# Gated linear attention with feed-forward: the other chunk's product in halves, and three feed-forward weights first

**Profiler page.** The page is one execution under the profiler, slowest core; times in us unless marked ns, Lnnn a source line. Parts: engine busy times, 40 slices in busy tenths (PEclk is TensorE's granted clock), DMA queues, the critical chain, the costliest instruction groups (busy, mean ns, idle before and its releaser), DMA issues.

```text
span 1060.5 us, 14275 instructions
## 1 busy us (share of the span) xinstructions
PE 1027.9 (97%) x4678; PEld 805.9 (76%) x4678; DVE 759.2 (72%) x1352; ACT 705.5 (67%) x1374; POOL 215.2 (20%) x132
## 2 busy tenths in 40 slices
PE   5889999999999999999999999999999898999998
PEld 3667777787777777777777787777777567888786
DVE  5767887887788778878887887788777975334322
ACT  3457877877788788878877877788777645233300
POOL 2212221211222221112221211222223520000000
PEclk9999999999999999999999999999999999999999
DMA  8442411220131013101401220131022303111011
GB/s 313 139 145 62 132 26 40 79 79 20 40 119 40 20 40 119 40 22 62 131 22 40 79 79 20 40 119 40 20 100 60 100 21 129 60 40 60 20 40 40
DMA packets 37947, 74.09 MB, mean 70 GB/s; under 512 B 3264, under 2 KB 19936, under 8 KB 35616
## 3 DMA queue, kind: packets, MB, share of 16 engines
q1 hardware_dynamic: 37056, 73.30, 21.5%
q10 hardware_dynamic: 864, 0.43, 0.1%
HBM read 69.38 MB, written 2.24 MB: 68 GB/s over the span
## 4 chain that ended last, share of the span: by engine, by line
PE 92%; DVE 3%; ACT 2%; issue 1%; DMA 1%; POOL 0%; SPq 0%; DVEq 0%; ACTq 0%; POOLq 0%
PE ps_q_gt L69 15%; PE ps_q_gt L71 15%; PE ps_q_gt L70 15%; PE ps_ss_o L69 6%; PE ps_ss_o L71 6%; PE ps_ss_o L70 6%; PE ps_s_y L799 5%; PE ps_kv_x L71 3%; PE ps_kv_x L70 3%; PE ps_kv_x L69 3%; PE ps_s_y L808 2%; PE ps_kv_x L822 2%; PE ps_s_y L69 2%; PE ps_s_y L71 2%; PE ps_s_y L70 2%; PE ps_ss_o L830 1%
## 5 line engine op out<-in xcount | busy, mean ns | idle before, releaser
L1867 POOL TENSOR_TENSOR q_sin<-q_sin,cst 128x512 f32<-128x512 f32 x64 | 89.4, 1397 | 300.8 <-ACT q_sin L1002 300.8
L69 PE MATMUL ps_q_gt<-hT_hi,wq_hi 128*128 128x512 f32 x256 | 125.2, 489 | 1.2 <-DVE q_cos L1388 1.2
L1855 POOL TENSOR_TENSOR dec<-dec,future 128x1024 f32<-128x1024 f32 x31 | 74.3, 2397 | 248.1 <-ACT expg L1021 248.1
L1583 DVE TENSOR_TENSOR prob<-ps_s_y,dec 128x512 f32<-128x512 f32 x63 | 43.5, 691 | 85.2 <-PE ps_s_y L799 84.5
L69 PE MATMUL ps_ss_o<-wo_hi,z_hi 128*128 128x512 f32 x260 | 102.5, 394 | 1.6 <-DVE z_lo L64 1.6
L69 PE MATMUL ps_q_gt<-hT_hi,wg_hi 128*128 128x512 f32 x256 | 103.3, 404 | 0.0
L71 PE MATMUL ps_ss_o<-wo_hi,z_lo 128*128 128x512 f32 x260 | 101.6, 391 | 0.0
L70 PE MATMUL ps_ss_o<-wo_lo,z_hi 128*128 128x512 f32 x260 | 101.5, 390 | 0.0
L71 PE MATMUL ps_q_gt<-hT_hi,wq_lo 128*128 128x512 f32 x256 | 100.7, 393 | 0.0
L71 PE MATMUL ps_q_gt<-hT_hi,wg_lo 128*128 128x512 f32 x256 | 100.6, 393 | 0.0
L70 PE MATMUL ps_q_gt<-hT_lo,wg_hi 128*128 128x512 f32 x256 | 100.5, 393 | 0.0
(11 more groups left out here) (274 smaller groups left out, 2617.2 us busy)
## 6 DMA issues: line engine op xcount, KB each, us to landing
dec<-gT_dram SPq DMA_DIRECT2D x32, 512.0 KB, 5.7
raw_q<-wq_in SPq DMA_DIRECT2D x32, 256.0 KB, 2.7
raw_g<-wg_in SPq DMA_DIRECT2D x32, 256.0 KB, 2.9
raw_o<-wo_in SPq DMA_DIRECT2D x8, 1024.0 KB, 7.1
raw_pair<-wkv_in SPq DMA_DIRECT2D x8, 512.0 KB, 4.6
raw_pair<-wgu_in SPq DMA_DIRECT2D x7, 512.0 KB, 3.3
raw_gu<-wgu_in SPq DMA_DIRECT2D x6, 512.0 KB, 3.3
x<-x_in SPq DMA_DIRECT2D x2, 1024.0 KB, 10.2
```

What stands on the lines that cost most here:

```text
L69: pe.matmul(out, w_hi, x_hi, start=first, stop=False)
L1583: nc.vector.tensor_tensor(prob[:], ps_s.rearrange("p (h i) -> p h i", h=GRP), dec[:, tile // 2 % 2, :, tile % 2], ALU.mult).then_inc(prob_ ...
L1855: nc.gpsimd.tensor_tensor(cells, cells, future[:].unsqueeze(1).broadcast_to([P, GRP * CPB, CHUNK]), ALU.add).then_inc(mask_done, 1)
L1867: nc.gpsimd.tensor_tensor(q2, q2, sinT, ALU.mult).then_inc(qsin_done, 1)
```

**Starting point.**

| what | value |
|---|---|
| time, median of 3 runs | 1062.1 us (1061.17 to 1062.36) |
| profiled execution, its own time | 1062.45 us |
| its span | 1060.5 us |
| PE busy | 1027.9 us, 97% |
| DVE busy | 759.2 us, 72% |
| ACT busy | 705.5 us, 67% |
| POOL busy | 215.2 us, 20% |
| PE share of the chain that ended last | 92% |
| DMA engines' mean rate | 70 GB/s |

**Computes.**

```python
h = _layernorm(x) * (1 + ca) + sa
q, k = rope(h @ Wq.T), rope(h @ Wk.T); v = h @ Wv.T
G = cumsum(dt * A)                                   # within a chunk
y_intra = einsum('bhnij,bhnjd->bhnid', (q k^T) * decay, v * dt)
y_inter = (q * exp(G)) @ state                       # state of the chunk before
y = rmsnorm(y_intra + y_inter) * gnorm_w * silu(h @ Wg.T)
x = x + ga * (y @ Wo.T)
h = _layernorm(x) * (1 + cb) + sb
x = x + gb * ((silu(h @ w_gate.T) * (h @ w_up.T)) @ w_down.T)
```

**Change tried.** The c = 1 product of values and `cross` is made of halves: ScalarE writes `cross_hi`, VectorE writes `cross_lo` over `cross`, and TensorE makes three products. Tiles 5 and 7 of the last group keep the whole product. `v` in whole precision is now copied only for the tail. Small tiles are merged (`gnorm_eps`) or laid over `cross_hi` (`gate_mag`, `gate_T`, `sel`). FIRST_W goes from 2 to 3; the third feed-forward tile uses the one-step Silu in place of exp, cap, log, exp and multiply, and the split of weight 3 and the layer norm steps around it change places.

```diff
-FIRST_W = 2
+FIRST_W = 3
...
-        gnorm = sb("gnorm", [P, 1])
+        gnorm_eps = sb("gnorm_eps", [P, 2])
...
-        v = sb("v", [P, 2, D])
+        v = sb("v", [P, D])
...
-        cross = sb("cross", [P, GRP, CHUNK])
+        cross, cross_hi = sb("cross", [P, GRP, CHUNK]), sb("cross_hi", [P, GRP, CHUNK], F32R)
+        cross_lo = over("cross_lo", [P, GRP, CHUNK], F32R, place["cross"])
...
-        eps_col = sb("eps_col", [P, 1])
...
-        sel = sb("sel", [P, C_END - C_SEL])
-        gate_mag, gate_T = (sb(n, [P, 2, B, KT]) for n in ("gate_mag", "gate_T"))
+        gate_mag, gate_T = (over(n, [P, 2, B, KT], F32, place["cross_hi"] + i * 8 * B * KT)
+                            for i, n in enumerate(("gate_mag", "gate_T")))
+        sel = over("sel", [P, C_END - C_SEL], F32, place["cross_hi"] + 16 * B * KT)
...
-            def y_product(g, t):
+            def y_product(g, t, whole_cross=False):
...
-                if c == 1:
+                if whole_cross:
                     pe.wait_ge(cross_done, g * 4 + (b + 1))
-                    nc.tensor.matmul(ps_y, v[:, b % 2], cross[:].rearrange("p h i -> p (h i)"),
+                    nc.tensor.matmul(ps_y, v[:], cross[:].rearrange("p h i -> p (h i)"),
                                      start=True, stop=False)
+                hi, lo, x_hi, x_lo = (p[:].rearrange("p h i -> p (h i)")
+                                      for p in (prob_hi, prob_lo, cross_hi, cross_lo))
                 pe.wait_ge(vlo_done, g * 4 + (b + 1))
+                if c == 1 and not whole_cross:
+                    pe.wait_ge(xlo_done, g * 4 + (b + 1))
+                    three_products(nc.tensor, ps_y, v_hi[:, b % 2, 0], v_lo[:, b % 2, 0], x_hi, x_lo, True, False)
...
-            y_product(g, 5)
+            y_product(g, 5, True)
...
             ln_turn(2)
+            ffn_gate(2)
             ln_turn(3)
-            ffn_gate(2)
+            ffn_up(2)
             ln_turn(4)
-            ffn_up(2)
...
+            def split_cross_hi(g, b):
+                act.wait_ge(cross_done, g * 4 + (b + 1))
+                nc.scalar.activation(cross_hi[:], cross[:], ACT.Copy).then_inc(xhi_done, 1)
...
                 if next_group and t == GRP + 1:
                     split_kv_hi(g + 1)
+                if c == 0:
+                    split_cross_hi(g, b)
                 round_squares(g, t)
...
             ln_rstd(3)
+            ln_rstd(4)
             ffn_hi(1)
+            split_w_hi(3)
+            ffn_silu(2)
             ln_modulate(2)
-            ln_rstd(4)
             ln_modulate(3)
-            ffn_exp(2)
+            ffn_hi(2)
             ln_modulate(4)
-            split_w_hi(3)
-            ffn_sigmoid(2)
-            ffn_hi(2)
             for e in range(EARLY_E, len(FFN)):
                 i, it, half = FFN[e]
+                if e == LAST_OF[i - 1] + 1 and i + 1 < len(W_ORDER):
+                    split_w_hi(i + 1)
                 ffn_silu(e)
-                if e > EARLY_E and e == LAST_OF[i - 1] + 1 and i + 1 < len(W_ORDER):
-                    split_w_hi(i + 1)
...
+            def split_cross_lo(g, b):
+
+                dve.wait_ge(xhi_done, g * 4 + (b + 1))
+                split_lo(nc.vector, cross_lo[:], cross[:], cross_hi[:]).then_inc(xlo_done, 1)
...
+                if t == 0:
+                    split_cross_lo(g, b)
                 if c == 0:
                     copy_scalars(g, b)
+                if c == 0:
+                    cap(g, t)
                 if t == 0:
                     split_o_lo(g)
-                if c == 0:
-                    cap(g, t)
+                if c == 0 and t > 0:
+                    split_cross_lo(g, b)
                 probabilities(g, t + 1)
...
+            ln_stats(7)
+            ln_variance(4)
             ffn_prod(1)
             ln_normalise(3)
-            ln_stats(7)
-            ln_variance(4)
             ffn_lo(1)
+            split_w_lo(3)
+            ln_normalise(4)
             ln_hi(2)
-            ln_normalise(4)
+            ffn_prod(2)
             ln_lo(2)
             ln_hi(3)
             ln_lo(3)
-            ffn_cap(2)
+            ffn_lo(2)
             ln_hi(4)
             ln_lo(4)
-            ffn_gated(2)
-            split_w_lo(3)
-            ffn_prod(2)
-            ffn_lo(2)
```

More of the change, by code:

```diff
@@ L97, in build @@
         ident = cst[:, C_ID:C_ID + P]
-        layer(nc, outer, place, cst, x1, hT_hi, hT_lo, tok, modT, gnorm, ident, modrow, gT_dram,
+        layer(nc, outer, place, cst, x1, hT_hi, hT_lo, tok, modT, gnorm_eps, ident, modrow, gT_dram,
               x_in, cT_in, wmod_in, wq_in, wg_in, wkv_in, wo_in, win_in, rows_in,
@@ L194, in pool_split_lo, with layer @@
         split_lo(self.nc.gpsimd, lo, self.hf[:, b % 2], hi).then_inc(self.lo_done[1], 1)
-def layer(nc, ctx, place, cst, x1, hT_hi, hT_lo, tok, modT, gnorm, ident, modrow, gT_dram,
+def layer(nc, ctx, place, cst, x1, hT_hi, hT_lo, tok, modT, gnorm_eps, ident, modrow, gT_dram,
           x_in, cT_in, wmod_in, wq_in, wg_in, wkv_in, wo_in, win_in, rows_in,
@@ L212, in sem @@
             return ctx.enter_context(nc.semaphore(name))
+        gnorm, eps_col = (gnorm_eps[:, i:i + 1] for i in range(2))
         wq_hi, wq_lo = (sb(n, [P, GRP, KT, D], F32R) for n in ("wq_hi", "wq_lo"))
@@ L283, in layer @@
             + [qT[:, 0, i] for i in range(GRP)] + [sg[:, 0, i] for i in range(2)]
-        v_late = over("v_late", [P, D], F32, place["sq_parts"])
+        v_late = over("v_late", [P, CPB, D], F32, place["sq_parts"])
         prob_late = over("prob_late", [P, GRP, CHUNK], F32, place["prob_hi"])
@@ L366, in layer @@
         cross_done = sem("cross_done")
+        xhi_done = sem("xhi_done")
+        xlo_done = sem("xlo_done")
         vlo_done = sem("vlo_done")
@@ L801, in scores @@
                                  start=True, stop=True).then_inc(s_ready, 1)
-            def y_product(g, t):
+            def y_product(g, t, whole_cross=False):
                 b, c = t // 2, t % 2
-                if c == 1:
+                if whole_cross:
                     pe.wait_ge(cross_done, g * 4 + (b + 1))
-                    nc.tensor.matmul(ps_y, v[:, b % 2], cross[:].rearrange("p h i -> p (h i)"),
+                    nc.tensor.matmul(ps_y, v[:], cross[:].rearrange("p h i -> p (h i)"),
                                      start=True, stop=False)
+                hi, lo, x_hi, x_lo = (p[:].rearrange("p h i -> p (h i)")
+                                      for p in (prob_hi, prob_lo, cross_hi, cross_lo))
                 pe.wait_ge(vlo_done, g * 4 + (b + 1))
+                if c == 1 and not whole_cross:
+                    pe.wait_ge(xlo_done, g * 4 + (b + 1))
+                    three_products(nc.tensor, ps_y, v_hi[:, b % 2, 0], v_lo[:, b % 2, 0], x_hi, x_lo, True, False)
                 pe.wait_ge(phi_done, g * 8 + (t + 1))
-                p_hi, p_lo = (p[:].rearrange("p h i -> p (h i)") for p in (prob_hi, prob_lo))
-                nc.tensor.matmul(ps_y, v_hi[:, b % 2, c], p_hi, start=c == 0, stop=False)
-                nc.tensor.matmul(ps_y, v_lo[:, b % 2, c], p_hi, start=False, stop=False)
+                nc.tensor.matmul(ps_y, v_hi[:, b % 2, c], hi, start=c == 0, stop=False)
+                nc.tensor.matmul(ps_y, v_lo[:, b % 2, c], hi, start=False, stop=False)
                 pe.wait_ge(plo_done, g * 8 + (t + 1))
-                nc.tensor.matmul(ps_y, v_hi[:, b % 2, c], p_lo, start=False, stop=True)\
-                    .then_inc(y_ready, 1)
+                nc.tensor.matmul(ps_y, v_hi[:, b % 2, c], lo, start=False, stop=True).then_inc(y_ready, 1)
             def cross_scores(g, t):
@@ L854, in y_exact @@
                 c = t % 2
-                tile, values = (prob_late, v_late[:]) if c else (prob, v[:, 1])
+                tile, values = (prob_late if c else prob), v_late[:, c]
                 if c == 1:
                     pe.wait_ge(cross_done, KVH * B)
-                    nc.tensor.matmul(ps_y, v[:, 1], cross[:].rearrange("p h i -> p (h i)"),
+                    nc.tensor.matmul(ps_y, v_late[:, 0], cross[:].rearrange("p h i -> p (h i)"),
                                      start=True, stop=False)
@@ L1033, in decays, with copy_v @@
                 last.then_inc(dec_done, 1)
-            def copy_v(g, b):
+            def copy_v(g, b, whole=False):
                 act.wait_ge(kv_ready, g * 4 + (b + 2))
                 ps_v = ps_kv.rearrange("p (c d) -> p c d", c=CPB)[:, :, D:2 * D]
-                nc.scalar.activation(v[:, (b + 1) % 2], ps_v[:, 0], ACT.Copy)
+                if whole:
+                    nc.scalar.activation(v[:], ps_v[:, 0], ACT.Copy)
                 nc.scalar.activation(v_hi[:, (b + 1) % 2], ps_v, ACT.Copy).then_inc(v_done, 1)
+            def split_cross_hi(g, b):
+                act.wait_ge(cross_done, g * 4 + (b + 1))
+                nc.scalar.activation(cross_hi[:], cross[:], ACT.Copy).then_inc(xhi_done, 1)
             def round_squares(g, t):
@@ L1080, in _ @@
```

(23 more changed lines are left out.)

**Estimate beforehand.** TensorE was taken to set the pace in the group loop; 1062.1 us less 5.6 (cross product), 2.2 (third-gate wait) and 0.9 (clock) gave 1053.4 us, range 1049.5 to 1057.5.

**Effect.** Change in run time: -1.4%.

The changed kernel takes 1046.24 us (median, 1045.92 to 1047.22), the kernel before beside it 1061.82 us: a ratio of 0.9855, 95% interval 0.9838 to 0.9872, so 15.6 us less. The prediction was 1053.4 us, 7.2 us above the measured time, and its range ended at 1049.5.

The account below looks back on a forecast made before the run.

Parts of the forecast that it names:

- TensorE sets the pace of the loop, and the added splits are absorbed: Group loop: TensorE busy 250.00 of 250.00 us; added VectorE split and ScalarE copy fit idle time, no TensorE wait.
- 5.6 us from the cross product: Attention loop: four products of halves replace the 1.10 us stretch, saving 0.19 us a pair over 30 pairs, 5.6 us.
- 2.2 us from the wait at the third gate: Feed-forward start: nearly all of TensorE's 2.26 us wait at 887.06 for the third gate goes, 2.2 us.
- half of the lost clock: Feed-forward start: clock 0.91 over 20 us costs 1.8 us; half, 0.9 us, goes with the gap.
- Three cures named for that wait: Feed-forward start: one-step silu, weight split moved ahead and third half-0 weight together remove nearly all the wait, 2.2 us.
- The strongest other way, later starts from moved addresses: Some 3,000 half-precision products each start 0.005 us later, losing 15 us, about 1068 us; slower by over 0.2%: 0.04.
- The new wait on the layer norm of the second half: Smaller miss: a delayed second-half layer norm makes a 1 to 3 us wait before the first half-1 gate.

Follow-up runs that it names:

- The feed-forward part alone: Kernel before with three weights first, one-step silu, moved layer norm steps and weight splits; cross product left whole: 1054.21 us, ratio 0.9923.
- The attention part alone: Kernel before with the cross product in halves, its splits and the moved tiles; feed-forward as before: 1053.74 us, ratio 0.9914.

**Why the prediction was wrong.**

The direction was right and the size was not: 8.7 us were forecast (1062.1 to 1053.4), 15.6 us were measured, and the main cause of the miss is a second wait in the feed-forward, near its end, that the prediction put at nothing: 3.8 us with the lower clock behind it. By the two traces, whose spans differ by 16.5 us, the other misses are 1.7 us at the start of the feed-forward, 1.0 us in the attention, and 1.3 us in the start-up, which is taken as chance.

The measured outcome has two causes of nearly equal weight. The feed-forward part alone made the kernel 7.6 us faster, with 8.4 us by its trace: two waits of TensorE went, each with a stretch of half clock behind it. The attention part alone made it 8.1 us faster, with 6.6 us by its trace: three short products stand in place of one long one.

**TensorE sets the pace of the loop, and the added splits are absorbed.** Right. TensorE stayed busy 250.00 of 250.00 us, VectorE's busy time rose from 201 to 210 us and ScalarE's from 198 to 203, and the split of the cross product took 0.6 us of the 2.28 us for which VectorE had waited on TensorE, leaving 1.68. ScalarE's copy was absorbed too, though not in the wait of 1.12 us before its sigmoid, which stayed; the wait before that one fell from 0.74 to 0.44 us.

**5.6 us from the cross product.** The mechanism is right and the term is 1.0 us too small: it was 6.6 us. The whole product and the product behind it held TensorE 0.19 us longer than four products of halves, as worked out, and a further 0.04 us a pair came from the products around it, which start 0.227 to 0.23 us apart and were a little wider apart in the old order. That makes 0.227 us a pair, one product's step, and 6.6 us over 29 pairs; the 30th pair's share went into a wait for VectorE's split of the squares, 2.04 us where it was 1.81. The Trainium skill, "FP8 and Floating Point Precision", section "TensorE Precision Notes", puts a true FP32 product at four passes through the array; the trace agrees, as the whole product took about 0.87 us, close to four steps of 0.227 us, and three products of halves take 0.68 us.

**2.2 us from the wait at the third gate, and half of the lost clock.** The wait went, all 2.26 us of it, and a smaller one of 0.43 us on the layer norm with it. The term for the clock is too small. The prediction took the granted clock of 0.91 over 20 us as 1.8 us of lost work and counted half as belonging to the wait. In these traces all of it does: some eight products behind the wait started 0.43 us apart, and with the wait gone the stretch had a clock of 1.00. From the last scores to the fifth feed-forward tile the kernel got 4.8 us shorter where 3.1 were counted; the two waits and the clock make 4.4 of it, and the last 0.4 us is not assigned. The Trainium skill, "TensorE: Matmul & The Clock Gate", section "Terms", takes the penalty as the throttled time times the share of the clock that is missing; the trace agrees, as the mean clock of 0.83 over the 10 us at the second wait, the one near the end, gives 1.7 us. With the wait of 2.03 us that is 3.7 us, and the end of the kernel got 3.8 us shorter.

**Three cures named for that wait: the one-step silu, the earlier weight split, the third half-0 weight.** The third weight is needed and is not enough. With three weights first and nothing else the kernel took 1066.78 us against 1061.63 us, and TensorE's wait grew to 3.32 us, because the fourth tile then needed a weight whose split stood behind the third tile's sigmoid steps. With the changed kernel put back to two weights first it took 1053.60 us in place of 1046.24 us, as the fourth tile waited 4.54 us for the last layer norm and 1.7 us of clock went behind that. So the third weight gives the layer norm one more tile's time. The silu and the order were only run together; that the silu helps because cap, logarithm, exponential and multiplication are gone is argued, not shown.

**A term that was missing: the wait near the end. This is the step that failed.** The loop over the feed-forward tiles had its split of the next weight moved ahead of the product with the up projection. The prediction spoke of it only for the early wait. In the kernel before, the last two weights have one half each to do; VectorE, which works in order, waited for the up projection of the last but one and split the last weight only then, so TensorE stood idle 2.03 us until 988.88 and ran at half clock behind it. The order alone, put into the kernel before, gave 4.1 us (ratio 0.9961, 0.9947 to 0.9975). Taken back in the changed kernel, where three such weights follow each other, it brought two waits of 2.03 us and cost 8.9 us, 7.7 of them in the end of the kernel by its trace. The profile before had this to show: TensorE was busy 47.97 of the 50 us from 960 on and its granted clock there was 0.97.

**The strongest other way, later starts from moved addresses.** It did not come: products of 512 columns start 0.227 us apart in both kernels. No kernel was run that moves the tiles and changes nothing else, so whether an offset can matter stays open. The new wait on the layer norm of the second half, which the prediction named as a smaller miss, did not come in the changed kernel either; with two weights first it did, the 4.54 us above.

The rest, 1.3 us between the two traces, is in the first 76 us, before the first of the changed products. The eight kernels traced, the two compared and the six variants, reach their first scores between 74.28 and 77.71 us, and not in step with their edits; it is taken as chance between executions.

**What to carry to other kernels.**

When work of a loop is sized by its waits, walk the whole loop to its irregular end: the iterations that are shorter than the rest are where an in-order engine's order starts to matter, and there a preparation for the next step should stand ahead of anything that waits for this step. Count a TensorE wait with the stretch of lower clock that can follow it, here 2.0 us with 1.7 us, and look in the trace whether it does. A change of several edits against one wait should be tried one by one: here one of them alone made the kernel slower.

**What the runs showed of the hardware.**

- Waits of TensorE of 2.03 us near the end were followed by 1.2 GHz, half of the full clock, in the kernel before, in the one with the attention part alone, and twice with the split put behind again (0.83 over 10 us each time, seven or eight products 0.43 us apart). With three weights first and nothing else, two waits of the same 2.03 us were followed by products 0.23 us apart and a clock of 1.00. In the changed kernel a wait of 2.04 us, at 815.53, left the clock at 1.00 as well. So a wait of this length can bring the drop and need not.
- Executions of one kernel differ with their granted clock: with three weights first and nothing else, 1062.26 us at 1.00 and 1069.35 us at 0.988.
- A product of two rounded halves, 128x512, starts 0.227 us behind the one before. A whole f32 one takes about 0.87 us; three in place of one are 0.19 us cheaper, and 0.227 us with the products around them.
- The wait at 988.88 is put down to "issue" in the profile, though a split on VectorE had ended just before it. Putting that split earlier, and nothing else, removed the wait, so "issue" ahead of a matmul can hide a wait for another engine.
